# Expert stage of a graph network's first layer: two of four inverse roots moved from GpSimd to VectorE, gate transposes moved into their own pair

## The chip, the cores and the metric

One core of a Trainium2 chip (trn2) runs the whole program. The metric is the device time of one execution in microseconds; the lower the better. Times come from three runs of the kernel before; the trace is one further, profiled execution.

## The reference, cut to what matters

The program is a two-layer graph network over 12500 nodes with 256 features in fp32. Only the end of layer 0 is touched by the change. There, for every node row:

```python
h   = segment_sum(norm * (xn @ W)[src]) + dinv^2 * (xn @ W) + b      # graph part
h   = relu(0.5 * (LN(h) * gamma + beta) + 0.5 * xn)                  # LN: (h - mean) * rsqrt(var + 1e-5)
mix = LN(softmax(q) @ context @ Wout) * mix_gamma                    # linear attention
x1  = x + h + mix
t   = LN(x1)                                                         # tokens of the experts
logits = t @ router; the 2 best of 8 experts get shares that sum to 1
out = x1 + t + sum_e combine[:, e] * (gelu(t @ w1[e] + b1[e]) @ w2[e] + b2[e])   # all 8 experts, dense
xn1 = LN(out)                                                        # the next layer's norm
```

The same stage also writes `out` and `xn1`, adds the next layer's attention context from `xn1`, and scatters the layer-1 edge records (212500 records of 12 bytes) into sorted order with indirect DMAs.

## The kernel before, in words

Everything concerned is in `finish_layer0` (L1283 to L2052). The 12500 rows are 100 tiles of 125 rows, handled as 50 pairs of tiles (`TE = 2`, `NP = 50`). One call of `run(i, ...)` is one pair's turn. In it three pairs are worked on at once: the experts of pair i (`moe`), the front part of pair f = i + 1 (graph part, query, mixer, tokens, router, gates), and the back part of pair b = i - 1 (next norm, keys, context). `pipeline` (L1380) calls `run` for a first pair without experts, then pair 0, then a hardware loop of 24 trips with two pairs each, then the last pair without a front part, and last a turn that has only the back part.

The order of the work is written out by hand: every engine walks the same 32 slots. `chunk(slot)` (L1371) gives each slot one piece of the expert work: `up(e, c)` (two 128x128 by 128x250 products, L1896) or `down(e, j)` (two products with 256 columns, L1904). ScalarE turns an `up` into `hidden` by gelu (L1771), VectorE adds a `down` to `acc` with the expert's share (`expert_sum`, L1544). Front and back work is put into given slots of each engine's list. Engines synchronise by semaphores alone, and each engine's list runs in its order.

The parts that matter here:

- **GpSimd** (L1443 to L1498). `rstd(which, pair)` (L1453) waits for a mean and variance that VectorE made, adds epsilon (L1457) and raises to the power -0.5 (L1460). `scatter(part)` (L1468) issues one indirect DMA (L1475) for each of the pair's `RPP = 34` record rows. The list is: rstd of the next norm (LN_X2, pair b), 8 DMAs, rstd of the graph part (LN_H), 6 DMAs, rstd of the mixer (LN_MIX), 3 DMAs, rstd of the tokens' norm (LN_X1), 17 DMAs; then a semaphore tells SyncE to load the next pair's records (L1430, L1431).
- **VectorE** (L1501 on). `statistics` (L1522) makes mean and variance; slot 0 has `back_norm`, slots 0 and 1 `x_and_sums`, slots 1 and 2 `add_b2` (L1547: adds the second bias product from PSUM to `acc`), slot 3 `back_rows` (L1563), slot 13 `gcn_residual`, slot 20 `mixer_residual`, slot 23 `tokens`, slots 27 and 28 the two best experts and the shares (`comb`).
- **TensorE** (L1869 on). `turn_gates(j)` (L2015) transposes `comb` of pair f in slots 30 and 31; `second_bias(j)` (L1908) multiplies the transposed shares by `b2` at slots 0 and 1 of the next turn; the second waits until `add_b2(0)` has read the PSUM tile `ps_M`. **ScalarE** copies the transposed shares out of PSUM (`keep_gates`, L1829, slots 30 and 31).

The order at the end of GpSimd's turn, and what VectorE must have done before the second bias of tile 1:

```python
                if back:
                    rstd(LN_X2, b)
                scatter(0)
                if front:
                    rstd(LN_H, f)
                scatter(1)
...
                    else:
                        eng.wait_ge(S.acc_ready, i * TE + 1)
                    eng.wait_ge(S.cT_kept, i * TE + j + 1)
```

Of the kernel before, what the change touches and what calls it, by code (L numbers as in the profile page):

```python
# [17 lines left out]
I32 = mybir.dt.int32  # L18
# [1264 lines left out]
def finish_layer0(nc, k):  # L1283
# [11 lines left out]
    with ExitStack() as ctx:  # L1295
# [41 lines left out]
        rs = sb("rstds", [P, 4, TE])  # L1337
        rec = sb("rec", [LANES, 2, RPP, 3], I32)
# [7 lines left out]
        LN_X2, LN_H, LN_MIX, LN_X1 = range(4)  # L1346

# [43 lines left out]
        def _(eng):  # L1391
# [24 lines left out]
            def run(i, n, turn, front=True, moe=True, back=True):  # L1416
                f, b = (i + 1 if moe else i), i - 1
                if front:
                    for j in range(TE):
                        if moe:  # L1420

                            eng.wait_ge(S.h_chain, f * 10 - 1 + j)
                        eng.dma_start(x[:, j, :], k.x[bass.ds(f * (P * TE) + j * P, P), :]).then_inc(x_in[j], 16)
# [20 lines left out]
        def _(eng):  # L1444
# [17 lines left out]
            def run(i, n, turn, front=True, moe=True, back=True):  # L1462
                f, b = (i + 1 if moe else i), i - 1


                shares = [0, RPP // 4, RPP * 5 // 12, RPP // 2, RPP]
# [35 lines left out]
        def _(eng):  # L1502
# [28 lines left out]

            def run(i, n, turn, front=True, moe=True, back=True):
# [3 lines left out]
                def expert_sum(e, j):  # L1536
# [3 lines left out]
                    if e == 0:  # L1540
                        eng.wait_ge(S.acc_ready, i * TE + j + 1)
# [29 lines left out]
                def x_and_sums(j):  # L1571
                    t = f * TE + j
                    eng.wait_ge(x_in[j], f * 16 + 16)
                    if moe:
                        eng.wait_ge(S.h_chain, f * 10 - 1 + j)
# [34 lines left out]

                def gcn_residual():
                    eng.wait_ge(rs_ready[LN_H], f + 1)
                    for step in range(5):
                        for j in range(TE):
                            if step:
                                eng.wait_ge(S.h_chain, f * 10 + step * 2 - 1 + j)
                            hj = h[:, j, :]
                            if step == 0:
                                ins = eng.tensor_scalar(hj, hj, mv[:, LN_H, j, 0:1], rs[:, LN_H, j:j + 1],
                                                        ALU.subtract, ALU.mult)  # L1620
                            elif step == 1:
                                ins = eng.tensor_tensor(hj, hj, half_gamma[:], ALU.mult)
                            elif step == 2:
                                ins = eng.tensor_tensor(hj, hj, half_beta[:], ALU.add)
                            elif step == 3:
# [9 lines left out]

                def mixer_residual():
                    eng.wait_ge(rs_ready[LN_MIX], f + 1)
                    for step in range(3):
                        for j in range(TE):
                            if step:  # L1640
                                eng.wait_ge(S.m_chain, f * 6 + step * 2 - 1 + j)
                            mj = mix[:, j, :]
                            if step == 0:
                                ins = eng.tensor_scalar(mj, mj, mv[:, LN_MIX, j, 0:1], rs[:, LN_MIX, j:j + 1],
                                                        ALU.subtract, ALU.mult)
                            elif step == 1:
                                ins = eng.tensor_tensor(mj, mj, mix_gamma[:], ALU.mult)
                            else:
                                ins = eng.tensor_tensor(acc[:, fn, j, :], acc[:, fn, j, :], mj, ALU.add)
                            ins.then_inc(S.m_chain, 1)  # L1650
                    statistics(LN_X1, f, acc[:, fn, :, :], S.m_chain, lambda j: f * 6 + 5 + j)
# [1565 lines left out]
```

## Time and profile before

| | us |
|---|---|
| median of 3 runs | 11663.05 |
| lowest and highest run | 11659.28, 11687.61 |
| the profiled execution's own time | 11662.76 |
| its span in the trace | 11661.2 |
| TensorE, VectorE, GpSimd, ScalarE busy, whole span | 8047.9, 5972.9, 5847.6, 1700.2 |
| expert stage: first and last start of an `up` product | 3891.3, 7379.4 |

The program has a dozen stages one after another; the expert stage is about 3500 us of the span. The line numbers are those of the kernel before. In a timeline, a row gives the start, the duration from the first start to the last end of xcount instructions, and in brackets how long the engine had been idle and what ended that. "issue" means that no release near the start is seen, "remote" that a semaphore update is seen whose instruction the trace does not show. Ends of matmuls are modelled; starts are measured.

### The profile page before, as it was taken

The page shows a single profiled execution, that of the slowest core. Times are in us where ns is not written, and L with a number is a line of the kernel's source. Part 1 is how long each engine was busy: PE and PEld are TensorE (multiplying, and loading weights), DVE is VectorE, ACT ScalarE, POOL GpSimd, SP SyncE. Part 2 cuts the span into 40 slices and gives each one's busy share as a digit, 9 for nine tenths or more (in the row PEclk, how much of TensorE's full clock was granted, in tenths as well). Part 3 has the DMA queues.
Part 4 walks back from the last instruction along what each step waited for, and adds up shares of the span by engine and source line. Part 5 has one row for each costly group of instructions (what it writes and reads, how often), then busy time and mean ns, then how long its engine had stood idle before and what let it go on. Part 6 is the DMA issues. An engine that isn't in the chain of part 4 may idle for free. (4 is left out here: it accounts for less than half of the span.)

```text
span 11661.2 us, 138544 instructions
## 1 busy us (share of the span) xinstructions
PE 8047.9 (69%) x34023; PEld 5813.1 (50%) x34023; DVE 5972.9 (51%) x19421; ACT 1700.2 (15%) x3225; POOL 5847.6 (50%) x6435
## 2 busy tenths in 40 slices
PE   4826666666666677777677777577777777777779
PEld 3614444444444455555555555354455555555547
DVE  5736565666656444444444444355555555556762
ACT  0000000000000233333333333000000000101210
POOL 2235555555555455555555555565655656661002
PEclk8657777777777788888888888688887888888989
DMA  1042222222222100000000000122222222222336
GB/s 47 28 113 83 84 82 82 84 83 85 84 84 83 35 13 14 13 13 13 13 13 14 13 13 13 55 86 84 85 83 84 88 83 88 87 87 77 96 81 167
DMA packets 464053, 737.22 MB, mean 63 GB/s; under 512 B 145169, under 2 KB 317487, under 8 KB 463067
## 3 DMA queue, kind: packets, MB, share of 16 engines
q0 software_dynamic: 235408, 493.09, 14.8%
q1 hardware_dynamic: 214944, 224.70, 6.8%
q10 hardware_dynamic: 13240, 15.44, 0.5%
q14 instruction: 435, 3.56, 0.1%
q8 instruction: 26, 0.43, 0.0%
HBM read 624.32 MB, written 108.50 MB: 63 GB/s over the span
## 5 line engine op out<-in xcount | busy, mean ns | idle before, releaser
L894 POOL DMA_INDIRECT sum_gathered<-table,sum_idx x3600 | 3505.2, 974 | 2354.5 <-PE sum_agg_res L959 1118.5
L959 PE MATMUL sum_agg_res<-sum_gathered,sum_lay 125*125 125x256 f32 x7200 | 2502.9, 489 | 1236.1 <-DVE sum_lay L925 434.6
L959 PEld LDWEIGHTS sum_agg_res<-sum_gathered,sum_lay 125*125 125x125 f32 x7200 | 1577.2, 236 | 1908.5 <-DVE all_sums L944 1003.9
L944 DVE TENSOR_TENSOR all_sums<-all_sums,sum_agg_res 125x256 f32 x3600 | 1512.0, 420 | 1593.4 <-PE sum_agg_res L959 778.7
L1475 POOL DMA_INDIRECT sorted_recs<-fin_rec,fin_pos x1700 | 1714.4, 1008 | 496.9 <-issue 496.6
L925 DVE TENSOR_SCALAR sum_lay<-all_lane,sum_dloc_now,sum_w_now 125x125 f32<-125x125 f32 x3612 | 1268.2, 351 | 21.0 <-DVE sum_xn_tiles L1076 10.8
L1544 DVE SCALAR_TENSOR_TENSOR fin_acc<-fin_ps_dn,fin_comb,fin_acc 125x256 f32<-125x256 f32 x800 | 385.8, 482 | 1559.0 <-remote 743.7
L1896 PE MATMUL fin_ps_up<-fin_tokens_T,fin_w 128*128 128x250 f32 x3200 | 981.6, 443 | 9.9 <-ACT fin_hidden L1771 8.1
L1904 PE MATMUL fin_ps_dn<-fin_w,fin_hidden 128*125 128x256 f32 x3200 | 844.4, 397 | 109.9 <-issue 73.9
L1896 PEld LDWEIGHTS fin_ps_up<-fin_tokens_T,fin_w 128*128 128x128 f32 x3200 | 683.7, 227 | 178.6 <-issue 80.0
L1904 PEld LDWEIGHTS fin_ps_dn<-fin_w,fin_hidden 128*125 128x125 f32 x3200 | 592.1, 194 | 224.6 <-issue 148.7
L1457 POOL TENSOR_SCALAR fin_var_eps<-fin_mean_var 125x2 f32<-125x2 f32 x200 | 44.6, 223 | 1128.8 <-DVE fin_mean_var L1529 1119.2
L1771 ACT ACTIVATE fin_hidden<-fin_ps_up,fin_b 128x250 f32<-128x250 f32 x800 | 376.1, 471 | 1041.5 <-PE fin_ps_up L1896 875.7
L2425 PE MATMUL sum_ps_A<-sum_w,sum_low 128*125 128x256 f32 x1600 | 408.8, 401 | 49.2 <-ACT sum_low L2348 46.3
L1059 DVE CUSTOM_DVE_ANT_0 sum_junk<-sum_src_hot,sum_ps_rank 125x100 f32<-125x100 bf16 x1700 | 335.8, 253 | 185.4 <-DMA plan_w_g<-in_edge_weight,plan_row_i 159.1
L2425 PEld LDWEIGHTS sum_ps_A<-sum_w,sum_low 128*125 128x125 f32 x1600 | 315.6, 199 | 191.6 <-issue 75.3
L2416 PE MATMUL sum_ps_C<-sum_x_T,sum_w 128*128 128x500 f32 x800 | 399.8, 624 | 7.6 <-issue 4.1
L1135 PE MATMUL sum_ps_rank<-sum_src_hot,sum_edges_after 125*125 125x100 bf16 x1700 | 210.0, 257 | 258.6 <-DVE sum_rank_now L1059 200.3
L1049 DVE TENSOR_TENSOR sum_src_hot<-sum_lane,steps_src_tile 125x400 bf16<-125x400 bf16 x425 | 243.8, 574 | 261.4 <-DMA plan_w_g<-in_edge_weight,plan_row_i 189.0
L1135 PEld LDWEIGHTS sum_ps_rank<-sum_src_hot,sum_edges_after 125*125 125x125 bf16 x1700 | 193.4, 173 | 364.4 <-DVE sum_rank_now L1059 252.4
L1915 PE MATMUL fin_ps_M<-fin_b,fin_comb_T 8*125 8x256 f32 x200 | 121.1, 706 | 292.8 <-DVE fin_acc L1551 270.2
L2673 POOL TENSOR_SCALAR slices_var_eps<-slices_mean_var 125x2 f32<-125x2 f32 x50 | 11.1, 221 | 615.7 <-DVE slices_mean_var L2716 603.6
(483 smaller groups left out, 10974.0 us busy)
## 6 DMA issues: line engine op xcount, KB each, us to landing
sum_gathered<-table,sum_idx POOLq DMA_INDIRECT x3600
sorted_recs<-fin_rec,fin_pos POOLq DMA_INDIRECT x1700
slice_weights<-slices_sw SPq DMA_DIRECT2D x50, 480.0 KB
out_sw<-slice_weights SPq DMA_DIRECT2D x50, 480.0 KB
deg_x_tiles<-in_x SPq DMA_DIRECT2D x100, 125.0 KB
sum_x_tiles<-in_x SPq DMA_DIRECT2D x100, 125.0 KB
fin_x<-in_x SPq DMA_DIRECT2D x100, 125.0 KB
x<-fin_acc SPq DMA_DIRECT2D x100, 125.0 KB
```

The costliest lines, as they stand in the source:

```text
L894: eng.indirect_dma_start(out=self.rows[:, s % self.RING, :], out_offset=None, in_=self.table, in_offset=bass.IndirectOffsetOnAxis(ap=self. ...
L925: ins = eng.tensor_scalar(self.lay[:, g % 2, l, :], k.lane[0:P, 0:P], self.dl[:, s:s + 1], self.wl[:, s:s + 1], ALU.is_equal, ALU.mult)
L944: eng.tensor_tensor(sums, sums, res, ALU.add).then_inc(self.added, 1)
L959: eng.matmul(self.res[s % self.RES][:, 0, :], self.lay[:, g % 2, l, :], self.rows[0:P, s % self.RING, :], start=True, stop=True).then_inc( ...
L1135: mm = eng.matmul(ps_rank[:, q, :], upper[:], hot[:, slot(b), q, :], start=False, stop=False, skip_group_check=True)
L1475: eng.indirect_dma_start(out=k.sorted_recs, out_offset=bass.IndirectOffsetOnAxis(ap=pos[:, n, r:r + 1], axis=0), in_=rec[:, n, r, :], in_o ...
L1544: eng.scalar_tensor_tensor(out=acc[:, n, j, :], in0=ps_dn[j][:, :], scalar=comb[:, n, j, e:e + 1], in1=acc[:, n, j, :], op0=ALU.mult, op1= ...
L1771: eng.activation(hid[:, e % 2, c, :], ps_up[c][:, :], ACT.Gelu, bias=b1[:, c, e:e + 1])\
L1896: mm = eng.matmul(ps_up[c][:, :], w1[:, e, m, c * H2:(c + 1) * H2], xtT[:, n, m, :, :], start=(m == 0), stop=(m == 1))
L1904: mm = eng.matmul(ps_dn[j][:, :], hid[:, e % 2, m, j * P:(j + 1) * P], w2[:, e, m, :], start=(m == 0), stop=(m == 1))
L2416: mm = eng.matmul(ps_C[u % 2][:, 0:T], w1[:, m, u * 128:(u + 1) * 128], xT[:, m, :], start=(m == 0), stop=(m == 1))
L2425: mm = eng.matmul(ps_A[j // 2][0:P, (j % 2) * D:(j % 2 + 1) * D], hid[:, u % 2, j * P:(j + 1) * P], w2[:, u, :], start=(u == 0 and j % 2 = ...
```

## The change

1. GpSimd keeps two of the four inverse roots, LN_MIX and LN_X1. Its list becomes: 14 DMAs, rstd LN_MIX, 3 DMAs, rstd LN_X1, 17 DMAs.
2. VectorE computes the roots of LN_X2 and LN_H by a new function `inverse_root`: 12 instructions on 125x2 elements (add epsilon, shift, multiply-add for the seed, three Newton steps of three instructions), four each in slots 0, 1, 2 and in slots 8, 9, 10.
3. `turn_gates`, `keep_gates`, `second_bias` and `add_b2` leave slots 30, 31, 0, 1, 2 and go to slots 19 to 24 of the pair's own turn; the second bias is added after expert 4 instead of before expert 0.
4. `gcn_residual` and `mixer_residual` are split so that the subtraction of the mean and gamma come before the root is there: 8 instructions in place of 10, and 4 in place of 6.
5. `shares` and `combine` go from slot 28 to slots 29 and 30 of VectorE.

```diff
@@ gpsimd @@
-                shares = [0, RPP // 4, RPP * 5 // 12, RPP // 2, RPP]
+                shares = [0, RPP * 5 // 12, RPP // 2, RPP]
...
-                if back:
-                    rstd(LN_X2, b)
                 scatter(0)
                 if front:
-                    rstd(LN_H, f)
+                    rstd(LN_MIX, f)
                 scatter(1)
                 if front:
-                    rstd(LN_MIX, f)
+                    rstd(LN_X1, f)
                 scatter(2)
-                if front:
-                    rstd(LN_X1, f)
-                scatter(3)
@@ vector @@
+            def inverse_root(which, pair, first, last):
+
+                v, y, r = ve[:, which, :], root[:, which, :], rs[:, which, :]
+                for step in range(first, last):
+                    if step == 0:
+                        eng.wait_ge(mv_ready[which], pair + 1)
+                        eng.nop(nofuse=True)
+                        ins = eng.tensor_scalar(v, mv[:, which, :, 1], LN_EPS, None, ALU.add)
+                    else:
+                        eng.wait_ge(rs_steps[which], pair * 11 + step)
+                        if step == 1:
+                            ins = eng.tensor_scalar(y.bitcast(I32), v.bitcast(I32), 1, None, ALU.logical_shift_right)
+                        elif step == 2:
+                            ins = eng.tensor_scalar(r.bitcast(I32), y.bitcast(I32), -1.0, ROOT_SEED, ALU.mult, ALU.add)
+                        elif step % 3 == 0:
+                            ins = eng.scalar_tensor_tensor(out=y, in0=r, scalar=-0.5, in1=r, op0=ALU.mult, op1=ALU.mult)
+                        elif step % 3 == 1:
+                            ins = eng.tensor_tensor(y, y, v, ALU.mult)
+                        else:
+                            ins = eng.scalar_tensor_tensor(out=r, in0=y, scalar=1.5, in1=r, op0=ALU.add, op1=ALU.mult)
+                    ins.then_inc(rs_ready[which] if step == 11 else rs_steps[which], 1)
...
                     if e == 0:
+                        eng.wait_ge(S.xt_added, i * TE + j + 1)
+                    elif e == B2_AFTER + 1:
                         eng.wait_ge(S.acc_ready, i * TE + j + 1)
...
                     eng.wait_ge(S.b2_done, i * TE + j + 1)
-                    eng.wait_ge(S.xt_added, i * TE + j + 1)
+                    eng.wait_ge(S.dn_kept, i * 16 + B2_AFTER * 2 + j + 3)
...
-                        if slot == 1 or slot == 2:
-                            add_b2(slot - 1)
+                        if slot == 22 or slot == 24:
+                            add_b2(slot // 2 - 11)
...
+                        if slot < 3:
+                            inverse_root(LN_X2, b, slot * 4, slot * 4 + 4)
...
+                        if 8 <= slot < 11:
+                            inverse_root(LN_H, f, slot * 4 - 32, slot * 4 - 28)
...
+                        elif slot == 10:
+                            gcn_scale()
...
+                        elif slot == 18:
+                            mixer_scale()
...
+                        elif slot == 29:
                             shares()
+                        elif slot == 30:
                             combine()
@@ scalar @@
+                        if slot == 20 or slot == 21:
+                            keep_gates(slot - 20)
...
-                        elif slot == 30 or slot == 31:
-                            keep_gates(slot - 30)
@@ tensor @@
-                        if slot < 2:
-                            second_bias(slot)
+                        if slot == 19 or slot == 20:
+                            turn_gates(slot - 19)
+                        elif slot == 21 or slot == 23:
+                            second_bias(slot // 2 - 10)
...
-                        elif slot == 30 or slot == 31:
-                            turn_gates(slot - 30)
```

The other lines of the diff follow from these: the semaphore targets of `h_chain` (8 instead of 10 a pair) and `m_chain` (4 instead of 6), which PSUM tile's release each transposition or product waits for, and the tile `roots`.

## Rows read from the trace of the kernel before

**Rows 1.** The profile's costliest groups, one row: line, engine, op | busy us, mean ns | idle before, releaser.

```profile
L1475 POOL DMA_INDIRECT sorted_recs<-fin_rec,fin_pos x1700 | 1714.4, 1008 | 496.9 <-issue 496.6
```

**Rows 2.** The instructions of line L1896: duration min/median/max ns, first and last start.

```profile
L1896 PE MATMUL fin_ps_up<-fin_tokens_T,fin_w x3200: 372/376/788, 3891.3 to 7379.4; 128*128 128x250 f32 x189
```

**Rows 3.** Busy time by window: PE, PEld, DVE, ACT, POOL busy, granted clock, DMA.

```profile
5011.00:5050.00 39.00, 34.71 (x163) 27.42 (x161) 22.99 (x78) 17.51 (x34) 18.73 (x21) 1.00 0.03 7
5050.00:5070.00 20.00, 5.03 (x13) 2.62 (x13) 3.94 (x12) 2.26 (x4) 11.88 (x14) 0.57 0.04 5
```

**Rows 4.** Timeline of TensorE, one turn's start and its end.

```profile
5008.78 1.03 PE L1904 MATMUL fin_ps_dn<-fin_w,fin_hidden 128*125 128x256 f32 x4
...
5050.72 1.10 PE L1904 MATMUL fin_ps_dn<-fin_w,fin_hidden 128*125 128x256 f32 x4 [0.33 <-issue]
5056.26 0.37 PE L2018 MATMUL fin_ps_T<-all_ident,fin_comb 125*8 125x125 f32 x1 [4.44 <-issue]
...
5069.87 1.21 PE L1915 MATMUL fin_ps_M<-fin_b,fin_comb_T 8*125 8x256 f32 x2 [9.86 <-DVE fin_acc L1551]
```

**Rows 5.** Timeline of VectorE in the same turn.

```profile
5010.92 0.48 DVE L1544 SCALAR_TENSOR_TENSOR fin_acc<-fin_ps_dn,fin_comb,fin_acc 125x256 f32<-125x256 f32 x1 [7.24 <-PE fin_ps_dn L1904]
...
5054.54 0.48 DVE L1544 SCALAR_TENSOR_TENSOR fin_acc<-fin_ps_dn,fin_comb,fin_acc 125x256 f32<-125x256 f32 x1 [3.96 <-remote]
5063.74 0.48 DVE L1544 SCALAR_TENSOR_TENSOR fin_acc<-fin_ps_dn,fin_comb,fin_acc 125x256 f32<-125x256 f32 x1 [8.71 <-remote]
5067.06 0.75 DVE L1525 BATCH_NORM_STATS2 fin_stats<-fin_acc 125x6 f32<-125x256 f32 x2 [2.84 <-issue]
```

**Rows 6.** Timeline of GpSimd: first and last DMA of the 8 and of the 17.

```profile
5000.93 1.06 POOL L1475 DMA_INDIRECT sorted_recs<-fin_rec,fin_pos  x1 [0.20 <-issue]
...
5009.89 0.96 POOL L1475 DMA_INDIRECT sorted_recs<-fin_rec,fin_pos  x1 [0.30 <-issue]
...
5042.30 1.18 POOL L1475 DMA_INDIRECT sorted_recs<-fin_rec,fin_pos  x1 [0.20 <-issue]
...
5062.76 0.96 POOL L1475 DMA_INDIRECT sorted_recs<-fin_rec,fin_pos  x1 [0.30 <-issue]
```

**Rows 7.** Timeline of GpSimd, last expert turn: first and last of 34 DMAs.

```profile
7316.00 1.06 POOL L1475 DMA_INDIRECT sorted_recs<-fin_rec,fin_pos  x1 [0.20 <-issue]
...
7357.86 0.96 POOL L1475 DMA_INDIRECT sorted_recs<-fin_rec,fin_pos  x1 [0.30 <-issue]
```

**Rows 8.** Timeline of TensorE in the last expert turn.

```profile
7314.90 1.21 PE L1915 MATMUL fin_ps_M<-fin_b,fin_comb_T 8*125 8x256 f32 x2 [3.68 <-DVE fin_acc L1551]
...
7329.16 1.11 PE L1896 MATMUL fin_ps_up<-fin_tokens_T,fin_w 128*128 128x250 f32 x4
7340.89 2.07 PE L1931 MATMUL fin_ps_M<-fin_w_k,fin_next_norm_T 128*125 128x256 f32 x4 [10.62 <-issue]
...
7364.68 3.75 PE L1904 MATMUL fin_ps_dn<-fin_w,fin_hidden 128*125 128x256 f32 x8 [12.34 <-DVE fin_acc L1544]
...
7376.16 1.89 PE L1904 MATMUL fin_ps_dn<-fin_w,fin_hidden 128*125 128x256 f32 x8
7377.89 1.85 PE L1896 MATMUL fin_ps_up<-fin_tokens_T,fin_w 128*128 128x250 f32 x8
```

**Rows 9.** Timeline of ScalarE and VectorE in the last expert turn.

```profile
7350.70 0.47 ACT L1771 ACTIVATE fin_hidden<-fin_ps_up,fin_b 128x250 f32<-128x250 f32 x1 [9.87 <-PE fin_ps_up L1896]
...
7383.27 0.48 DVE L1544 SCALAR_TENSOR_TENSOR fin_acc<-fin_ps_dn,fin_comb,fin_acc 125x256 f32<-125x256 f32 x1 [0.38 <-PE fin_ps_dn L1904]
```

**Rows 10.** Busy time by window in the last expert turn, columns as in rows 3.

```profile
7316.00:7328.00 12.00, 11.30 (x47) 9.44 (x47) 2.78 (x6) 2.72 (x6) 9.26 (x10) 0.87 0.16 44
7328.00:7364.00 36.00, 11.97 (x31) 7.29 (x29) 0.48 (x1) 3.34 (x8) 23.51 (x25) 0.62 0.02 2
```

**Rows 11.** Timeline of VectorE: small dependent instructions, one after another.

```profile
5048.72 0.17 DVE L1693 RECIPROCAL fin_gate<-fin_gate 125x2 f32<-125x2 f32 x1
5048.93 0.17 DVE L1695 TENSOR_TENSOR fin_gate<-fin_gate 125x2 f32<-125x2 f32 x1
```

More of the change, by code:

```diff
@@ L1337, in finish_layer0 @@
         rs = sb("rstds", [P, 4, TE])
+        root = sb("roots", [P, 4, TE])
         rec = sb("rec", [LANES, 2, RPP, 3], I32)
@@ L1609, in query_softmax, with gcn_scale @@
                        .then_inc(S.qn_ready, 1)
+                def gcn_scale():
+                    eng.wait_ge(mv_ready[LN_H], f + 1)
+                    eng.nop(nofuse=True)
+                    for j in range(TE):
+                        eng.scalar_tensor_tensor(out=h[:, j, :], in0=h[:, j, :], scalar=mv[:, LN_H, j, 0:1],
+                                                 in1=half_gamma[:], op0=ALU.subtract, op1=ALU.mult)\
+                           .then_inc(S.h_chain, 1)
                 def gcn_residual():
                     eng.wait_ge(rs_ready[LN_H], f + 1)
-                    for step in range(5):
+                    eng.nop(nofuse=True)
+                    for step in range(1, 4):
                         for j in range(TE):
-                            if step:
-                                eng.wait_ge(S.h_chain, f * 10 + step * 2 - 1 + j)
+                            eng.wait_ge(S.h_chain, f * 8 + step * 2 - 1 + j)
                             hj = h[:, j, :]
[L1618 to L1622, printed above, removed]
+                            if step == 1:
+                                ins = eng.scalar_tensor_tensor(out=hj, in0=hj, scalar=rs[:, LN_H, j:j + 1],
+                                                               in1=half_beta[:], op0=ALU.mult, op1=ALU.add)
                             elif step == 2:
-                                ins = eng.tensor_tensor(hj, hj, half_beta[:], ALU.add)
-                            elif step == 3:
                                 ins = eng.scalar_tensor_tensor(out=hj, in0=xn[:, j, :], scalar=0.5, in1=hj,
@@ L1634, in gcn_residual, with mixer_scale @@
                             ins.then_inc(S.h_chain, 1)
+                def mixer_scale():
+                    eng.wait_ge(mv_ready[LN_MIX], f + 1)
+                    eng.nop(nofuse=True)
+                    for j in range(TE):
+                        eng.scalar_tensor_tensor(out=mix[:, j, :], in0=mix[:, j, :], scalar=mv[:, LN_MIX, j, 0:1],
+                                                 in1=mix_gamma[:], op0=ALU.subtract, op1=ALU.mult)\
+                           .then_inc(S.m_chain, 1)
                 def mixer_residual():
                     eng.wait_ge(rs_ready[LN_MIX], f + 1)
[L1638 to L1651, printed above, removed]
+                    eng.nop(nofuse=True)
+                    for j in range(TE):
+                        eng.wait_ge(S.m_chain, f * 4 + 1 + j)
+                        eng.scalar_tensor_tensor(out=acc[:, fn, j, :], in0=mix[:, j, :], scalar=rs[:, LN_MIX, j:j + 1],
+                                                 in1=acc[:, fn, j, :], op0=ALU.mult, op1=ALU.add).then_inc(S.m_chain, 1)
+                    statistics(LN_X1, f, acc[:, fn, :, :], S.m_chain, lambda j: f * 4 + 3 + j)
                 def tokens():
@@ L1829, in keep_gates @@
                 def keep_gates(j):
[L1830 removed]
+                    t = i * TE + j
                     eng.wait_ge(S.cT_done, t + 1)
[L1832 removed]
+                    if inner or i > 0:
                         eng.wait_ge(S.b2_done, t - 1)
@@ L2005, in turn_tokens @@
                 def turn_tokens(j):
-                    eng.wait_ge(S.xT_kept if j else S.qT_kept, f * TE + (1 if j else TE))
+                    if j == 1:
+                        eng.wait_ge(S.xT_kept, f * TE + 1)
+                    elif moe:
+                        eng.wait_ge(S.cT_kept, i * TE + TE)
+                    else:
+                        eng.wait_ge(S.qT_kept, f * TE + TE)
                     eng.wait_ge(S.xt_ready, f * TE + j + 1)
@@ L2010, in router @@
                 def router(j):
-                    eng.wait_ge(S.r_kept if j else S.mix_kept, f * TE + (1 if j else TE))
+                    if j == 1:
+                        eng.wait_ge(S.r_kept, f * TE + 1)
+                    elif moe:
+                        eng.wait_ge(S.acc_ready, i * TE + TE)
+                    else:
+                        eng.wait_ge(S.mix_kept, f * TE + TE)
                     eng.wait_ge(S.xT_kept, f * TE + j + 1)
```

43 lines of the change are left out of this document (25 added, 18 removed).

## The prediction

> **What bounds the kernel now.** I read the page first. The expert stage runs from 3891 to 7379 us [rows 2]: 3488 us for 50 turns, 69.8 us each. In it no engine is busy for the whole turn, so the question is what a turn waits for. The table by windows splits a turn in two: for 39 us TensorE is 89% busy at a granted clock of 1.00, and for the next 20 us, at the turn's end, it is 25% busy at 0.57 [rows 3]: all at 2.4 GHz, then mostly at 1.2. The reader should see in the timelines what those 20 us are. TensorE issues the down product of expert 7 at 5050.72, and it should be over at 5051.82 [rows 4]. VectorE stands idle and has nothing else to do, yet it starts the sum of that product only at 5063.74, released by a semaphore update: 11.9 us late; the sum before it, released at 5054.54, is of a product over by 5049.4, 5 us late [rows 5]. So it is not the share transposes alone that cost the turn's end: **signals of finished matmuls arrive late**.
>
> What goes with the lateness is GpSimd. It issues 17 indirect DMAs in a row, one each 1.265 us (the mean instruction is 1.008 us [rows 1]), from 5042.30 to 5063.72 [rows 6], and the late sum starts 0.02 us after the last of them ends. The run of 8 DMAs at the turn's start ends at 5010.85; the product issued at 5008.78, modelled to be over at 5009.81, is summed at 5010.92 [rows 4 to 6]. A run of 8 is just long enough.
>
> The last expert turn has no front part, so there GpSimd issues all 34 DMAs with no root between, from 7316.00 to 7358.82, 42.8 us [rows 7]. That turn is a trial of a long run. TensorE is busy 11.3 of the first 12 us, then 12.0 of 36 [rows 10], with gaps of 10.62 and 12.34 us; the up product issued at 7329.16 reaches ScalarE at 7350.70 [rows 8, 9]. 0.48 us of VectorE's work gets done in those 36 us. No share transposes lie in that stretch, only plain expert products and keys. From 7364 on, with GpSimd silent, TensorE issues two pieces in 1.73 us [rows 8]. I take it that a run of indirect DMAs holds back TensorE's completions from some 8 us after its start until its end and a little beyond. Why, the trace does not show.
>
> **The price of a run.** The last expert turn took from 7314.90 to 7383.27, 68.4 us [rows 8, 9]. Its work at full pace: 32 pieces at 1.73 / 2 = 0.86, 27.7 us, and for each of the two back tiles a transposition, the keys with their bias and the context, an estimated half, one and a half and one piece, together 5.2 us, and 0.5 us of bias: 33.4 us. The excess is 35 us for a run of 42.8: **a run costs its length less about 8 us**. On the run of 17 the rule gives 21.4 - 8 = 13.4; the gaps there are 4.44 + 9.86 = 14.3 [rows 4]. On the run of 8 it gives 9.9 - 8 = 1.9. Together 15.3 us in each turn of before; what is left, 54.5, is work with its own small waits.
>
> **The change, part by part.**
>
> *GpSimd's list.* Two roots go. Each cost GpSimd about 1.3 us, in idle time, so nothing is gained there. But the root of LN_X2 stood between the 17 DMAs of one turn and the first 8 of the next, and that of LN_H between 8 and 6. Without them, 17 and 14 are one run of 31. Nothing else parts them: SyncE loads the next records when the last DMAs are queued, which in the trace of before is over well within the run's rest (the rows above have the next DMA follow the root by 0.2 us [rows 6, 7]). The run is 31 x 1.265 = 39.2 us, and it starts as before at slot 21. By the rule it costs 31.2 us in place of 15.3: **+15.9**. The lower bound counts only TensorE's two long gaps in the last turn [rows 8], 23.0 us in the 34.8 above the 8, so 20.6 in 31.2, and 12.0 x 0.38 = 4.6 us for the work done there at a clock of 0.62 [rows 10]: 25.2 us, **+9.9**. I take +11.5, near the lower end, because an inner turn has front work that the last one lacked and that can use each signal that comes through.
>
> *Roots on VectorE.* 24 dependent small instructions, 0.2 us each (0.21 from start to start [rows 11]): 4.8 us. VectorE has the time (22.99 of 39 [rows 3]). On the path lie the eight ahead of the second `x_and_sums`, because TensorE turns that tile in slot 3: +1.6 us; between 0, if TensorE is held anyway, and 2.5.
>
> *Share transposes and second bias in slots 19 to 24.* At the turn's end TensorE waits, after the late signal of 5063.74, until 5069.87 for `add_b2` [rows 4, 5]: 6.1 us, of which 2.84 before the next norm's statistics [rows 5] are not of the moved work, at the loop's branch. Part of that pause stays, an estimated 2 us of the 2.84 over the turns with and without a branch, so the wait goes for 6.1 - 2 = 4.1, **-4.1**; between 0, where the hold covers it, and -6.1. In their new place the shares have been ready for a long time, but the transposition of tile 1 in slot 20 waits for ScalarE's copy, which stands behind the gelu of slot 19, and the second bias of tile 1 for VectorE's `add_b2(0)`: I put one piece of 0.86 us for both, between 0 and 2. Late next is the transposition of the front tiles.
>
> *Residuals split.* Four fewer instructions of 256 columns on VectorE, not on the path: 0, hidden by TensorE's pieces; without that cover -1.3. Moving `shares` and `combine` one and two slots later costs nothing, since nobody now waits for them before slot 19 of the next turn.
>
> **Sum.** 11.5 + 1.6 - 4.1 + 0.9 = +9.9 us a turn, 79.7 in place of 69.8. There are 48 such junctions (475 us), and the last two turns' runs, 17 and 34, become one of 51, which by the rule loses one more grace of 8 us, cut to 0 here against the root's pause. The profiled execution took 11662.8 (the median is 11663.05): 11662.8 + 475 = 12138, so **12140 us**. The own range of this case: +6 (9.9 - 6.1 + 1.6 + 0.6) to +17 (15.9 - 2 + 1.6 + 1.5) a turn, 11950 to 12480.
>
> One rule of the Trainium skill speaks against this. The Trainium skill, SBUF — State Buffer, "Who interferes with whom", says that DMA never contends with a compute engine and that TensorE waits on nobody's SBUF port. By it the late signals would have nothing to do with GpSimd's DMAs, and this is the first rival below, with its 10910. The trace speaks against it in the last expert turn.
>
> **Rivals.** (1) *The holds are the share chain's* and go with it (0.19). For it: the lateness sits at the turn's end, among the moved work. Against it: the same lateness in the last turn, far from any transposition of shares. Then the gaps of 14.3 [rows 4] go, some 1.4 at the run of 8, and half of the 5 us that the work between them took at half clock [rows 3]; 2.5 us of roots and copy come: -15.7 a turn, 48 x 15.7 = 754, **10910 us**. It decides if completions are prompt within a run. (2) *The run parts after all* (0.12), because the records come late after the branch: runs of 17 and 14, 13.4 + 9.7 = 23.1 against 15.3, +7.8 - 1.6 = +6.2 a turn: **11960 us**. (3) *More gets done within a run* (0.09): front work keeps TensorE at half its pace there, so the hold costs about as before and the parts cancel: **11660 us**, half of it above the bound. That the change leaves the roots' results late for their users is no rival: the last root on VectorE ends by slot 10, its user stands in slot 13.
>
> **Chances.** The forecast has 0.60. A difference of 0.3%, 35 us, is about what a measurement of this kernel can tell. Faster by more: rival 1 and a third of rival 3, 0.22; within: 0.03; slower by more: 0.75. The range must leave out rival 1 alone: 11600 to 12480.
>
> **What would show it.** Right: the DMA rows of a turn in runs of 31 and 3; `up` starts about 80 us apart; sums of VectorE released as the run ends; a granted clock near 0.7 in the stage; GpSimd idle some 30 us before LN_MIX. The moved share parts right: no wait of TensorE over 1 us at its transposes in slots 19 and 20. Wrong: matmuls released promptly 15 to 35 us into a run of DMAs, or a turn under 69 us.

## The result and the profile after

The kernel after takes 12149.93 us (median of 8 runs, 12117.19 to 12178.55) against 11667.41 us for the kernel before on the same chips (8 runs, 11652.84 to 11687.61): a ratio of 1.0412, 95% interval 1.0394 to 1.043. The forecast was 12140 us. Its profiled execution took 12142.08 us, 479.3 us more than the one of before. Where they went is not quite where the forecast had them, so I read the trace in the same order as before.

The page's costliest groups, two rows: the DMAs, and GpSimd's first instruction of a root (columns as in [rows 1]).

```profile
L1478 POOL DMA_INDIRECT sorted_recs<-fin_rec,fin_pos x1700 | 1645.3, 968 | 508.0 <-issue 507.0
...
L1460 POOL TENSOR_SCALAR fin_var_eps<-fin_mean_var 125x2 f32<-125x2 f32 x100 | 36.3, 363 | 1810.9 <-DVE fin_mean_var L1527 1810.8
```

The DMAs cost the same 1.0 us each. The idle time ahead of the two roots that are left is 1810.9 us, 36 us in each of 50 turns: GpSimd has nothing to do for half a turn, and has its work in one piece in the other half. The expert stage, by the instructions of the `up` product (L1932 now):

```profile
L1932 PE MATMUL fin_ps_up<-fin_tokens_T,fin_w x3200: 372/376/788, 3883.6 to 7949.4; 128*128 128x250 f32 x189
```

4065.8 us for 50 turns, **81.3 us a turn** in place of 69.8 [rows 2]. That is 578 us more, not 479: I come back to the other 98. The table by windows, from 8 us into a turn's run of DMAs to its next root (columns as in [rows 3]):

```profile
5078.00:5109.00 31.00, 5.83 (x15) 3.90 (x13) 5.13 (x22) 0.00 (x0) 23.68 (x25) 0.63 0.04 4
5109.00:5146.00 37.00, 29.88 (x130) 23.74 (x131) 19.40 (x65) 17.06 (x32) 0.91 (x3) 0.85 0.07 21
```

For 31 us TensorE is 19% busy at a granted clock of 0.63, and in the next stretch the clock is 0.85, still below 1.00. The last two columns tell that it is not the amount of traffic: in those 31 us the DMA engines are 4% busy and move 4 GB/s, in the faster stretch behind them 7% and 21 GB/s. The timeline of GpSimd shows what runs in those 31 us, and when its next root comes:

```profile
5069.98 1.18 POOL L1478 DMA_INDIRECT sorted_recs<-fin_rec,fin_pos  x1 [0.20 <-issue]
...
5108.08 0.95 POOL L1478 DMA_INDIRECT sorted_recs<-fin_rec,fin_pos  x1 [0.30 <-issue]
5144.98 0.51 POOL L1460 TENSOR_SCALAR fin_var_eps<-fin_mean_var 125x2 f32<-125x2 f32 x1 [35.95 <-DVE fin_mean_var L1527]
```

31 DMAs without a break, 39.1 us, as forecast. TensorE in the same stretch:

```profile
5064.98 0.27 PE L2071 MATMUL fin_ps_T<-all_ident,fin_comb 125*8 125x125 f32 x1 [0.69 <-ACT fin_comb_T L1870]
...
5069.36 0.69 PE L1953 MATMUL fin_ps_M<-fin_b,fin_comb_T 8*125 8x256 f32 x2 [0.65 <-DVE fin_acc L1573]
...
5075.58 2.88 PE L1940 MATMUL fin_ps_dn<-fin_w,fin_hidden 128*125 128x256 f32 x12
...
5083.59 2.04 PE L1940 MATMUL fin_ps_dn<-fin_w,fin_hidden 128*125 128x256 f32 x4 [5.14 <-DVE fin_acc L1566]
5085.43 3.54 PE L1932 MATMUL fin_ps_up<-fin_tokens_T,fin_w 128*128 128x250 f32 x8
5115.75 2.04 PE L1932 MATMUL fin_ps_up<-fin_tokens_T,fin_w 128*128 128x250 f32 x4 [26.78 <-ACT fin_hidden L1807]
```

At its new place the share chain costs TensorE 0.69 and 0.65 us, and in no turn is one of these waits over 0.70 us. Then nothing is issued between 5089 and 5115.75. Who should have released it? ScalarE's first gelu of the `up` products issued from 5085.43 on, and VectorE's sums (ScalarE's row is the loading of the gelu's table, the first thing it does once it is released):

```profile
5113.93 1.28 ACT L1807 ACT_TABLE_LOAD   x1 [36.52 <-remote]
```

```profile
5076.72 0.48 DVE L1566 SCALAR_TENSOR_TENSOR fin_acc<-fin_ps_dn,fin_comb,fin_acc 125x256 f32<-125x256 f32 x1 [0.33 <-issue]
...
5082.96 0.48 DVE L1566 SCALAR_TENSOR_TENSOR fin_acc<-fin_ps_dn,fin_comb,fin_acc 125x256 f32<-125x256 f32 x1 [5.27 <-remote]
...
5092.15 0.48 DVE L1566 SCALAR_TENSOR_TENSOR fin_acc<-fin_ps_dn,fin_comb,fin_acc 125x256 f32<-125x256 f32 x1 [8.23 <-remote]
...
5102.64 0.48 DVE L1566 SCALAR_TENSOR_TENSOR fin_acc<-fin_ps_dn,fin_comb,fin_acc 125x256 f32<-125x256 f32 x1 [9.02 <-issue]
...
5107.12 0.17 DVE L1537 TENSOR_SCALAR fin_var_eps<-fin_mean_var 125x2 f32<-125x2 f32 x1
5107.32 0.17 DVE L1541 TENSOR_SCALAR fin_roots<-fin_var_eps 125x2 int32<-125x2 int32 x1
5107.53 0.22 DVE L1543 TENSOR_SCALAR fin_rstds<-fin_roots 125x2 int32<-125x2 int32 x1
```

The last two sums of the pair are those at 5092.15 and 5102.64. The first of them is of the last of the three products in the row of 5075.58, over by 5078.5, the second of that at 5083.59, over by 5085.6: 14 and 17 us late. The gelu of a product issued by 5089 starts at 5113.93, 4.9 us after the run's end. So here a completed matmul's signal gets through once in nine to eleven microseconds. That the matmuls themselves were over is inferred, since their ends are modelled: TensorE went on to start eight more from 5085.43 on, while the sum of a product started before 5078 still stood open. VectorE's signals are prompt in the same stretch: the steps of the new root follow each other by 0.20 and 0.21 us (5107.12 to 5107.53), and TensorE starts at 5083.59, 0.15 us after the sum of 5082.96 has ended. It is TensorE's completions that are late there, as in [rows 5, 8, 9].

This holds for VectorE only up to the run's end. The next turn's run ends at 5191.6, and TensorE's late signals are through at 5194.44; around and between these times VectorE waits for its own semaphores too, at the second instruction of `x_and_sums` and at steps of the root:

```profile
5190.91 0.48 DVE L1603 SCALAR_TENSOR_TENSOR fin_sum_self<-fin_xn,all_dinv,all_sums 125x256 f32<-125x256 f32 x1 [2.39 <-issue]
...
5193.69 0.16 DVE L1545 SCALAR_TENSOR_TENSOR fin_roots<-fin_rstds 125x2 f32<-125x2 f32 x1 [1.24 <-issue]
5195.08 0.16 DVE L1547 TENSOR_TENSOR fin_roots<-fin_roots,fin_var_eps 125x2 f32<-125x2 f32 x1 [1.24 <-issue]
```

Without DMAs in the stage (dmas_last, below) no step of a root between 4700 and 5300 us waits 0.8 us; in the kernel after nine do.

### The profile page after: what moved, and what is told of

The parts are those of the page before. It is cut to its first block and busy times, and to the rows that moved or that the text cites. A ratio compares the mean times of both kernels' runs of the same rounds, so it can differ in the third digit from the quotient of the medians.

```text
span 12140.5 us, 140428 instructions
## 1 busy us (share of the span) xinstructions
PE 7891.7 (65%) x34023; PEld 5735.2 (47%) x34023; DVE 6122.9 (50%) x20421; ACT 1686.3 (14%) x3225; POOL 5678.8 (47%) x6235
## 5 line engine op out<-in xcount | busy, mean ns | idle before, releaser
L959 PE MATMUL sum_agg_res<-sum_gathered,sum_lay 125*125 125x256 f32 x7200 | 2462.8, 482 | 1134.9 <-DVE sum_lay L925 426.7
L959 PEld LDWEIGHTS sum_agg_res<-sum_gathered,sum_lay 125*125 125x125 f32 x7200 | 1552.6, 233 | 1795.6 <-DVE all_sums L944 893.8
L1478 POOL DMA_INDIRECT sorted_recs<-fin_rec,fin_pos x1700 | 1645.3, 968 | 508.0 <-issue 507.0
L1932 PE MATMUL fin_ps_up<-fin_tokens_T,fin_w 128*128 128x250 f32 x3200 | 964.2, 433 | 1237.2 <-ACT fin_hidden L1807 1173.7
L1932 PEld LDWEIGHTS fin_ps_up<-fin_tokens_T,fin_w 128*128 128x128 f32 x3200 | 670.0, 223 | 1386.7 <-ACT fin_hidden L1807 1214.9
L1940 PE MATMUL fin_ps_dn<-fin_w,fin_hidden 128*125 128x256 f32 x3200 | 891.8, 409 | 305.7 <-issue 179.5
L1460 POOL TENSOR_SCALAR fin_var_eps<-fin_mean_var 125x2 f32<-125x2 f32 x100 | 36.3, 363 | 1810.9 <-DVE fin_mean_var L1527 1810.8
L2843 PE MATMUL slices_ps_acc<-slices_xn,slices_sw 125*128 125x257 f32 x800 | 230.9, 440 | 121.3 <-DVE slices_sw L2794 121.3
```

The lines of the kernel that those rows point to most:

```text
L959: eng.matmul(self.res[s % self.RES][:, 0, :], self.lay[:, g % 2, l, :], self.rows[0:P, s % self.RING, :], start=True, stop=True).then_inc( ...
L1478: eng.indirect_dma_start(out=k.sorted_recs, out_offset=bass.IndirectOffsetOnAxis(ap=pos[:, n, r:r + 1], axis=0), in_=rec[:, n, r, :], in_o ...
L1932: mm = eng.matmul(ps_up[c][:, :], w1[:, e, m, c * H2:(c + 1) * H2], xtT[:, n, m, :, :], start=(m == 0), stop=(m == 1))
L1940: mm = eng.matmul(ps_dn[j][:, :], hid[:, e % 2, m, j * P:(j + 1) * P], w2[:, e, m, :], start=(m == 0), stop=(m == 1))
```

## The experiments

Twelve kernels; each was compared with the kernel before on the same chip, where a ratio stands. In the expectations theory A is the prediction's (a run of indirect DMAs holds TensorE's completions); rival B is the prediction's first rival, with the loss put on VectorE's roots; rival C is told in each. They give some turns 1 to 2% longer than the table does (81.7, 50.1, 64.8 and 58.1 us for 81.3, 49.5, 64.1 and 57.2), and nothing hangs on that. "Stage" is from the first to the last start of an `up` product in the trace, and a turn is a fiftieth of it, as in [rows 2].

| kernel | GpSimd's runs of DMAs in a turn | ratio to before | stage us | turn us |
|---|---|---|---|---|
| before | 17, 8, 6, 3 | | 3488.1 | 69.8 |
| after | 31, 3 | 1.0412 (1.0394 to 1.043) | 4065.8 | 81.3 |
| roots_back | 17, 8, 6, 3 | 0.9848 (0.981 to 0.9886) | 3319.2 | 66.4 |
| x2_back | 17, 14, 3 | 1.0219 (1.0183 to 1.0254) | 3766.0 | 75.3 |
| before_roots | 31, 3 | 1.0431 (1.039 to 1.0472) | 4068.0 | 81.4 |
| dmas_last | none | 1.0886 (1.0843 to 1.0929) | 2473.6 | 49.5 |
| before_dmas_last | none | one run | 2681.9 | 53.6 |
| copies_for_dmas | none; copies | one run | 2532.1 | 50.6 |
| paced | 17, 4, 5, 5, 3 | 0.9734 (0.9709 to 0.9758) | 3206.0 | 64.1 |
| cut4 | up to 17 and 9, 7 or 8 | 0.9826 (0.9795 to 0.9857) | 3353.4 | 67.1 |
| drain11 | 11, 3, 3, 11, 6 | 0.9833 (0.9804 to 0.9863) | 3329.9 | 66.6 |
| paced2 | 5, 5, 5, 4, 5 and some 9 to 15 | 0.9566 (0.9533 to 0.96) | 2990.3 | 59.8 |
| drain6 | 6, 6, 2, 3, 6, 6, 5 | 0.943 (0.9402 to 0.9458) | 2860.7 | 57.2 |
| drain6_early | 6, 6, 4, 6, 6, 6 | 0.9393 (0.9376 to 0.941) | 2739.2 | 54.8 |

**Undo and redo the parts.** roots_back is the kernel after with `rstd(LN_X2, b)` and `rstd(LN_H, f)` on GpSimd as before, and the calls of `inverse_root` taken out:

```diff
-                shares = [0, RPP * 5 // 12, RPP // 2, RPP]
+                shares = [0, RPP // 4, RPP * 5 // 12, RPP // 2, RPP]
...
+                if back:
+                    rstd(LN_X2, b)
                 scatter(0)
+                if front:
+                    rstd(LN_H, f)
+                scatter(1)
```

> The kernel after with both moved roots back on GpSimd, so that its DMAs fall into runs of 17, 8, 6 and 3 again; the share transposes, the second bias and the split residuals stay where the change put them. Theory A (a run of indirect DMAs holds TensorE's completions from about 8 us after its start, and costs its length less 8 us): the turn falls from 81.7 us to 69.8 - 4.1 + 0.9 = 66.6 us, about 11500 us in all, a little below the kernel before. Rival B (the late signals belong to the share chain, and the loss of the change is the two roots' chain on VectorE): the turn falls to about 54 us, 10900 us. Rival C (the moved share transposes cost the time, not the runs): the turn stays near 80 us, 12100 us.

Measured: 66.4 us a turn, 11514.16 us (before on that chip: 11703.91). It is below the kernel before, at theory A's value, and 12 us a turn above rival B's. So the changed places of the share transposes are no loss, and the loss sits in parts 1 and 2 of the change.

x2_back gives back only LN_X2's root:

```diff
+                if back:
+                    rstd(LN_X2, b)
                 scatter(0)
```

> The kernel after with only the root of LN_X2 back on GpSimd: the run of 31 DMAs is parted into 17 and 14, everything else stays, LN_H on VectorE too. Theory A: 13.4 + 9.7 = 23.1 us of holds in place of 31.2, and 1.6 us of roots leave the path, so the turn falls by 9.7 us to 72 us: about 11670 us. Rival B (VectorE's roots): only the 1.6 us of eight small instructions go, 12070 us. Rival C: no change, 12150 us.

Measured: 75.3 us a turn, 11937.71 us. The direction is theory A's and far from rivals B and C, but the two steps are not of the size expected: parting 31 into 17 and 14 gives back 6.0 us, where 9.7 was expected; parting 14 into 8 and 6 (and LN_H's root back) gives 8.9, where the rule has 7.8.

before_roots is the other half: the kernel before with parts 1 and 2 alone.

```diff
-                if back:
-                    rstd(LN_X2, b)
                 scatter(0)
...
+                        if slot < 3:
+                            inverse_root(LN_X2, b, slot * 4, slot * 4 + 4)
+                        elif slot == 3:
```

> The kernel before with parts 1 and 2 of the change alone: the roots of LN_X2 and LN_H on VectorE, GpSimd's runs 31 and 3; the share transposes, the second bias and the residuals stay as before. Theory A: 69.8 + 11.5 + 1.6 = 82.9 us a turn, some 12290 us. Rival B: 69.8 + 1.6, 11740 us. Rival C (the moved share transposes are the loss): 11660 us.

Measured: 81.4 us a turn, 12201.3 us. With before, after and roots_back this makes a square: the moved share chain with the split residuals (parts 3 to 5) is worth 3.4 us a turn where the runs are short (69.8 to 66.4) and 0.1 us where they are 31 long (81.4 to 81.3). TensorE's timeline of before_roots shows why; the rows are those of the second bias:

```profile
5111.47 1.21 PE L1938 MATMUL fin_ps_M<-fin_b,fin_comb_T 8*125 8x256 f32 x2 [0.21 <-issue]
...
5130.04 1.21 PE L1938 MATMUL fin_ps_M<-fin_b,fin_comb_T 8*125 8x256 f32 x2 [15.40 <-issue]
```

The second one waits 15.40 us, inside the run of DMAs that began at 5089.9. The wait for `add_b2` is within that hold, and when it is moved away TensorE waits as long for something else.

**Take the DMAs out.** dmas_last is the kernel after, and before_dmas_last the kernel before, with the records' loads and DMAs in a loop of their own behind the stage:

```diff
             pipeline(eng, run)
+            pipeline(eng, scatter)
```

> The kernel after with all 1700 indirect DMAs and their record loads taken out of the expert stage and issued behind it, one pair after another; nothing is left out, so the whole takes about 1700 x 1.265 = 2150 us more for the DMAs by themselves, less what the stage gains. What counts is the expert stage's own turn. Theory A: 81.7 - 31.2 = 50.5 us a turn, and the granted clock of the stage near 1.00. Rival B or C (the DMAs have no part in it): 81 us a turn still.

> The kernel before with all 1700 indirect DMAs behind the stage, its four roots on GpSimd and its share transposes at the turn's end. Theory A: 69.8 - 15.3 = 54.5 us a turn; the moved shares and roots then are worth 54.5 - 50.1 = 4.4 us where nothing is held. Rival: the holds stay in part since they are the share chain's, over 58 us.

The `up` product in dmas_last and in before_dmas_last, a turn of dmas_last by window, and the whole stage by window in before, before_dmas_last, after and dmas_last:

```profile
L1927 PE MATMUL fin_ps_up<-fin_tokens_T,fin_w x3200: 372/374/766, 3904.6 to 6378.2; 128*128 128x250 f32 x189
```

```profile
L1889 PE MATMUL fin_ps_up<-fin_tokens_T,fin_w x3200: 372/376/787, 3853.7 to 6535.6; 128*128 128x250 f32 x189
```

```profile
5003.00:5053.00 50.00, 44.17 (x201) 34.37 (x200) 31.40 (x112) 21.45 (x42) 2.17 (x4) 0.97 0.05 16
```

```profile
3891.30:7379.40 3488.10, 2503.14 (x10209) 1898.10 (x10209) 1424.93 (x4569) 1100.16 (x2123) 1892.37 (x2085) 0.82 0.06 13
3853.70:6535.60 2681.90, 2398.01 (x10208) 1865.61 (x10208) 1415.58 (x4569) 1096.64 (x2123) 181.62 (x392) 0.90 0.05 14
3883.60:7949.40 4065.80, 2426.07 (x10212) 1872.60 (x10213) 1578.21 (x5569) 1087.72 (x2126) 1749.42 (x1893) 0.79 0.05 11
3904.60:6378.20 2473.60, 2243.90 (x10213) 1742.24 (x10214) 1562.63 (x5569) 1087.91 (x2126) 106.16 (x196) 0.98 0.05 16
```

dmas_last takes 49.5 us a turn at a granted clock of 0.98 over the stage, before_dmas_last 53.6 at 0.90; in the turn shown TensorE is busy 44.17 of 50 us. What the DMAs cost is now measured by a difference: **16.2 us a turn before (the rule: 15.3) and 31.8 after (31.2)**. It is not waiting alone: for the same matmuls TensorE's busy time is 182 us longer in after than in dmas_last (2426 and 2244 us), so some 3.6 us of the 31.8 go with the lower clock, 0.79 against 0.98, and 2.1 of the 16.2 likewise. With the DMAs out, the change made the turn 4.1 us shorter. 3.1 us of that are TensorE's busy time (2398 and 2244 us, at 0.90 and 0.98). dmas_last keeps both roots on VectorE, so those instructions are not the loss.

**Is it GpSimd being busy?** copies_for_dmas is dmas_last with 14, 3 and 17 copies on GpSimd where the DMAs were:

```diff
+                    for r in range(first, last if moe else first):
+                        eng.wait_ge(copied, i * 34 + r + 1)
+                        eng.tensor_copy(idle_b[:], idle_a[:]).then_inc(copied, 1)
```

> The kernel with all indirect DMAs behind the stage, and in their old places (14, 3, 17 a turn) as many copies on GpSimd, of 128x384 elements in SBUF (about a microsecond each), so that GpSimd is as busy as before with arithmetic in place of DMAs; nothing is left out. Theory A: it is DMAs that hold the signals, so the stage's turn stays within 2 us of the 50.1 us without them. Rival C (a busy GpSimd, or its use of SBUF, holds the others): about 80 us a turn.

GpSimd's row of 31 copies, and TensorE's windows while it ran and behind it:

```profile
5002.96 19.85 POOL L1478 COPY fin_idle_b<-fin_idle_a 125x384 f32<-125x384 f32 x31
```

```profile
5003.00:5023.00 20.00, 14.87 (x70) 11.84 (x68) 13.82 (x47) 6.79 (x12) 15.91 (x31) 0.93 0.01 2
5023.00:5048.00 25.00, 24.63 (x113) 19.43 (x113) 16.82 (x57) 13.43 (x26) 0.00 (x0) 0.99 0.09 31
```

50.6 us a turn, 1.1 more than without copies. The tiles have 125 partitions, and a copy took 0.64 us from start to start and not the microsecond meant, so the row is 19.85 us long and not 39; still that is longer than 8 us, and TensorE was busy 14.87 of the 20 us at a clock of 0.93, against 5.83 of 31 at 0.63 beside DMAs. In the 25 us behind the copies the DMA engines moved 31 GB/s, and TensorE was busy 24.63 of them. So neither a GpSimd busy in SBUF nor DMA traffic as such holds the signals; GpSimd's indirect DMAs do. The Trainium skill, SBUF — State Buffer, "Who interferes with whom", says that TensorE and ScalarE never wait on another's port. For the copies this trace agrees (1.1 us a turn), and what holds the signals is then not GpSimd's own reading and writing of SBUF.

**Part the run.** If the length of a run is what costs, the same 34 DMAs in short runs are nearly free. paced lets groups wait for VectorE's expert sums, cut4 does that at three places of the run of 31:

```diff
+        PACE = {4: 2, 8: 4, 13: 6, 21: 10, 25: 12, 30: 14}
...
                     for r in range(shares[part], shares[part + 1]):
+                        if r in PACE:
+                            eng.wait_ge(S.dn_kept, i * 16 + 2 + PACE[r])
+                            eng.nop(nofuse=True)
```

> The kernel after with the 34 DMAs parted by waits of GpSimd on VectorE's expert sums (4, 4, 5, 5, then LN_MIX, 3, LN_X1, then 4, 5, 4), so that no run is longer than 5 unless GpSimd is late; the work is the same. Theory A: no run reaches 8 us, no holds, so the turn comes near the 50.1 us that it took without any DMA in the stage, with 2 to 4 us for roots that stand behind DMAs: 52 to 54 us, some 10700 us in all. If it were the mere number of DMAs in a turn, wherever they stand, that cost 31.7 us, the turn would stay at 81 us.

> The kernel after with its run of 31 cut by three waits of GpSimd on VectorE's expert sums into 7, 7, 9 and 8 (and the 3). Theory A: the runs of 9 and 8 cost 3.4 and 1.9 us more or less, those of 7 one each: 7 us over the 50.1 us without DMAs, 57 us a turn, 10900 us in all. If a run's cost were proportional to its DMAs and not to what lies beyond the first 8 us, the turn would stay at 81 us.

Measured: 64.1 and 67.1 us a turn, and 2.7% and 1.7% faster than before: the direction is right, the sizes are not. Both traces show why: a wait for something that has long happened parts nothing. In paced the groups behind LN_X1 and the next turn's first stand without a gap, 17 DMAs in 21.4 us from 5042.6 on, for which the rule gives 13.4; 64.1 less 49.5 is 14.6. In cut4 there is a run of 17 in many turns too (from 5049.9), and LN_MIX comes behind DMAs.

drain6 and drain11 make the pause certain: GpSimd waits until its own DMAs have landed. paced2 mixes both.

```diff
+        DRAIN = (0, 6, 12, 23, 29)
...
+                        if r in DRAIN:
+                            if r:
+                                eng.wait_ge(scattered[n], turn * (16 * RPP) + 16 * r)
+                                eng.nop(nofuse=True)
+                            elif not isinstance(i, int) or i > 0:
+                                eng.wait_ge(scattered[1 - n], (turn + n) * (16 * RPP))
```

> The kernel after, but GpSimd waits for its own DMAs to have landed before it issues the next, after 6, 12, 23, 29 and 34 of the 34: runs of 6, 6, 2, 3, 6, 6 and 5, none over 7.6 us, parted by a landing each (an estimated 2 us). Same work. Theory A: no holds; the turn is the 50.1 us without DMAs, or what GpSimd needs for itself, 43 us of DMAs, 2.6 of two roots and 5 x 2 of landings, 55.6 us, whichever is longer, and up to 4 us where a root comes behind DMAs: 56 to 60 us, 10900 us in all. If a pause as short as this does not let the held signals out, the run counts as one and the turn stays near 80 us.

> As the kernel with runs of 6, with waits for the landing after 11, 28 and 34 only: runs of 11, 3, 3, 11 and 6. Theory A by the rule of length less 8 us: two runs of 13.9 us cost 5.9 each, 11.8 over the 50.1, near 62 us a turn with the pauses inside it, 11200 us in all. If a run's cost grew from its first DMA (1.02 us for each of the 31, as 31.7 us over 31 would also allow), or a short pause let nothing out, about 80 us.

> The kernel after, its 34 DMAs in groups of 5, 5, 5, then LN_MIX, 4, LN_X1, then 5, 5 and 5: the second and third group wait for VectorE's third and fifth expert sum, the last two and the next turn's first for the landing of the group before them. In the kernel with waits on sums alone the groups behind LN_X1 and the next turn's first ran together to a run of 17 (turn 64.8 us); this parts them. Theory A: 64.8 - 13.4 = 51.4, and GpSimd's own 43 + 2.6 + some 6 us of pauses = 52: 52 to 55 us a turn, about 10700 us in all. Against it: if the holds come from the share of time that GpSimd issues DMAs and not from the length of a run, no gain over 64.8 us.

Measured: 57.2, 66.6 and 59.8 us a turn. Runs of 6 come where theory A has them. Runs of 11 cost 17.1 us over the 49.5 in place of the rule's 11.8, so at 11 the rule is some 5 us a turn too cheap. paced2 missed its 52 to 55, since some of its groups ran together again (one of 10 and one of 15 DMAs within the two turns from 5000 on). In drain6 GpSimd itself is late; its timeline, and VectorE's row for the mean that its root waits for:

```profile
5024.01 0.96 POOL L1486 DMA_INDIRECT sorted_recs<-fin_rec,fin_pos  x1 [4.31 <-DMA sorted_recs<-fin_rec,fin_pos]
...
5033.18 0.96 POOL L1486 DMA_INDIRECT sorted_recs<-fin_rec,fin_pos  x1 [1.89 <-DMA sorted_recs<-fin_rec,fin_pos]
5034.44 0.96 POOL L1486 DMA_INDIRECT sorted_recs<-fin_rec,fin_pos  x1 [0.30 <-issue]
5035.44 0.24 POOL L1461 TENSOR_SCALAR fin_var_eps<-fin_mean_var 125x2 f32<-125x2 f32 x1
```

```profile
5022.52 0.25 DVE L1535 BATCH_NORM_AGGREGATE fin_mean_var<-fin_stats 125x2 f32<-125x6 f32 x2
```

The mean is there at 5022.8, the root starts at 5035.44. The last kernel moves DMAs from ahead of LN_MIX to behind LN_X1, and lets the records be loaded earlier:

```diff
-                shares = [0, RPP * 5 // 12, RPP // 2, RPP]
+                shares = [0, 12, 16, RPP]
...
+        DRAIN = (0, 6, 22, 28)
...
+                                eng.sem_inc(S.share_done, 1)
...
-                    eng.wait_ge(scattered[1 - n], (turn + n) * (16 * RPP))
-                    eng.sem_inc(S.share_done, 1)
```

> The kernel with runs of 6, changed in GpSimd's list alone: 12 DMAs, LN_MIX, 4, LN_X1, 18, with waits for the landing before rows 0, 6, 22 and 28 (runs of 6, 6, 4, 6, 6, 6), and the signal that lets SyncE load the next records given at the turn's first wait and not at its end. In the kernel with runs of 6 no run held anything, but its turn took 58.1 us, since GpSimd was late itself: LN_MIX came 13 us after its mean in every second turn, and the records' load stood open at the turn's start. Theory A: GpSimd's list is now 43 + 2.6 + 4 pauses of 2 to 4 us, 54 to 58 us, and nothing is held: 54 to 57 us a turn, 10700 to 10850 us in all. If the turn of 58.1 us had been holds in part (pauses that let out some of the signals), it would stay at 58: 10900 us.

Measured: 54.8 us a turn, 10813.25 us where the kernel before takes 11520.65 on that chip, 6.1% less. The stage runs at a granted clock of 0.95. This is the version to keep: it beats both kernels. Its 6.1% hold the rest of the change too (roots_back alone is 1.5% faster than before), and the waits were not tried on the kernel before.

## Why the prediction came out

**What bounds the stage.** Right, and shown: without the DMAs the turn is 49.5 and 53.6 us (the prediction had 54.5 for before), with copies in their place 50.6, and the same DMAs in runs of at most 6 leave 54.8. Rival 1 (the holds are the share chain's) falls with roots_back: 66.4 us a turn where it asks for 54. Rival 2 (the run parts) falls with the trace: 31 DMAs in 39.1 us. Rival 3 (more gets done within a run) falls too: TensorE was busy 5.83 of 31 us.

**The terms.** GpSimd's list was put at +11.5 between +9.9 and +15.9; it is 31.8 - 16.2 = +15.6, nearly the upper bound. The step that failed was the choice near the lower one, "because an inner turn has front work that the last one lacked and that can use each signal that comes through": an inner turn gets no more done in a run than the last one (TensorE busy 5.83 of 31 us against 11.97 of 36 [rows 10]). The other parts were put at 1.6 - 4.1 + 0.9 = -1.6; without DMAs they are 49.5 - 53.6 = -4.1. Two misses of 4.1 and 2.5 with opposite signs leave a turn of 81.3 where 79.7 was forecast. Which of the roots and the share chain made the -4.1 was not taken apart without DMAs; with short runs the share chain and the split residuals alone gave -3.4 (forecast -3.2), with long ones -0.1, the bound "0, where the hold covers it".

**The sum.** The stage gave +578 us, not +475. Outside it the profiled kernel after was 98 us shorter, and nearly all of that is in the second gather stage, which the change doesn't touch. The whole stage by window, first before, then after:

```profile
7485.00:10554.00 3069.00, 2276.23 (x7770) 1570.00 (x7771) 1613.23 (x4575) 280.92 (x447) 1849.01 (x1946) 0.82 0.28 86
```

```profile
8057.00:11032.00 2975.00, 2230.38 (x7776) 1542.48 (x7777) 1614.18 (x4575) 281.73 (x447) 1832.77 (x1946) 0.84 0.29 89
```

3069 and 2975 us, by the first and last gather, for the same instructions, at a clock of 0.82 and 0.84. That the total came within 10 us of the forecast is therefore in part luck. The other traces have 2948 to 3077 us there, and I found no rule in them: before_roots, with a stage as slow as after's, has 3014, before_dmas_last 3077, drain6 2953. What sets it stays open.

**The signs named.** Right: runs of 31 and 3, `up` 82 us apart, GpSimd idle 34 to 36 us before LN_MIX, no wait over 1 us at the moved transposes. Half right: the sums are released late, but the pair's last two within the run (5092.15 and 5102.64) and not as it ends; only ScalarE's gelu comes behind the end. Wrong: a granted clock near 0.7 in the stage; it was 0.79 (0.82 before): 0.63 in the 31 us shown, 0.85 in the 37 behind them.

**The rule.** "A run costs its length less about 8 us" gave 15.3 and 31.2 where 16.2 and 31.8 were measured, and 13.4 for the 14.6 of paced. For 14 and 17 in a row with one root between it gives 23.1, and 25.8 was measured (75.3 - 49.5); for runs of 11 it is low by 5 us. And the 8 us are not a free allowance, as drain6_early shows: with pauses of 1.9 us between runs of 6, something still comes late. GpSimd, TensorE and ScalarE there:

```profile
5021.10 0.96 POOL L1486 DMA_INDIRECT sorted_recs<-fin_rec,fin_pos  x1 [2.89 <-DMA sorted_recs<-fin_rec,fin_pos]
...
5027.41 0.96 POOL L1486 DMA_INDIRECT sorted_recs<-fin_rec,fin_pos  x1 [0.30 <-issue]
5030.25 0.96 POOL L1486 DMA_INDIRECT sorted_recs<-fin_rec,fin_pos  x1 [1.89 <-DMA sorted_recs<-fin_rec,fin_pos]
```

```profile
5026.01 0.69 PE L1975 MATMUL fin_ps_M<-fin_b_k,fin_ones 1*125 1x256 f32 x2
```

```profile
5029.72 0.38 ACT L1835 ACTIVATE fin_kexp<-fin_ps_M 125x256 f32<-125x256 f32 x1 [3.18 <-remote]
```

The bias product issued at 5026.01 is over by 5026.7 and reaches ScalarE at 5029.72, in the pause. Of the 5.3 us between 54.8 and 49.5 some are such holds and some GpSimd's own list; they were not taken apart.

## What to carry to other kernels

Before you move a small instruction off an engine because it is cheap there, look at what it separates: here two roots of 1.3 us were what parted 31 indirect DMAs in GpSimd's queue, and taking them out cost 15.6 us a turn. Where GpSimd issues more than six or so indirect DMAs in a row beside matmuls, look in the timeline for consumers of TensorE that start late without having been busy; a wait of GpSimd for its own landings after each six is a cheap cure (81.3 to 57.2 us a turn here, and 54.8 with the list put in a better order). And measure such a cost by moving the suspected work out of the stage whole: the difference gave what the DMAs cost in all, waiting and clock together (16.2 and 31.8 us), where the parts of the change depended on each other (3.4 or 0.1 us for the same move).

## What the hardware showed that was not expected

- Within a run of indirect DMAs TensorE's completions are not stopped but dribble through: in after at 5082.96, 5092.15, 5102.64 and 5113.93, nine to eleven us apart, and the last of them 4.9 us after the run's end. In the next turn they come at 5166.23, 5173.99, 5183.17 and 5194.44, 7.8 to 11.3 us apart, the last 2.8 us after the end.
- VectorE's waits on itself take 0.20 us within the run, but up to 2.39 us around its end, until TensorE's late signals are through. Whether ScalarE's signals are late within a run this turn can't tell: ScalarE stood idle for 36.52 us.
- 31 copies on GpSimd in 19.85 us cost the others 1.1 us a turn; a turn's indirect DMAs, 31 of them in 39.1 us, cost 31.8.
- GpSimd's DMAs land soon: the next could start 1.89 us after the last one's issue had ended in drain6_early, though once 2.89 us there and once 4.31 us in drain6.
- Why indirect DMAs do this to TensorE's signals, no run here tells. Whether it is GpSimd's issuing or the DMA engines' small scattered writes was not parted either: every kernel that stopped the one stopped the other. It was not tried with fewer rows in each DMA, nor with DMAs of GpSimd that are not indirect.
